# Rotations, normalisation and first loads of a local-attention block ordered anew on an eight-core Trainium2 kernel

## The diff under test

POOL rotates tile 1 as well as tile 0, forms the cosines of tiles 2 and 3, and then the units of tiles 4 to 7; the units of tiles 8 to 15 come one at a time behind the cosines of tiles 4 to 11. From tile 4 on, a cosine also waits for the sines of the tile before it. DVE has no rotation in the projection loop any more. The norms are written into every second place of a wider tile whose other places hold 1e-12; a reduction by maximum over the pairs stands in for the floor, and the reciprocal writes `ss` itself, so that three instructions become two. The queue asks for the mask and the tables when x has landed. The layer norm of tiles 4 to 15 is finished behind the first `take`, tiles 4 to 7 by DVE and 8 to 15 by POOL under a semaphore of their own; PE turns the later groups one step later. DVE waits for the tables ahead of its attention loop and not ahead of its projection loop.

```diff
+LN_POOL = range(8, NT)
...
+                sp.wait_ge(S["x_in"], 16 * (NGR - 1))
                 sp.dma_start(K.valid[:, :], dram["valid"]).then_inc(S["consts"], 16)
                 given.load_tables(sp, S)
...
+            nc.gpsimd.memset(nrm[:, :, :, 1], 1e-12).then_inc(S["floor_set"], 1)
...
-                ln_apply(pool, nc.gpsimd, K, S, 1)
+                ln_apply(pool, nc.gpsimd, K, S, 1, LN_POOL, "ln_y_pool")
...
                     pool.wait_ge(S["unit"], TILE_BASE[L] + i + 1)
+                    if which == 0 and i >= 4:
+                        pool.wait_ge(S["sin_part"], 2 * (TILE_BASE[L] + i))
                     past(pool, S["rot"], TILE_BASE[L] + i - 1)
...
                     cosine(0)
                     sine(nc.gpsimd, 0)
                     cosine(1)
-                    pool.wait_ge(S["cos_part"], TILE_BASE[L] + 1)
-                    pool.wait_ge(S["sin_part"], 2 * TILE_BASE[L] + 2)
-                    nc.gpsimd.tensor_tensor(qk[:, 0], ta[:, 0], tb[:, 0], ALU.add).then_inc(S["rot"], 1)
-                    units(1)
-                    units(2)
+                    sine(nc.gpsimd, 1)
+                    for i in range(2):
+                        pool.wait_ge(S["cos_part"], TILE_BASE[L] + i + 1)
+                        pool.wait_ge(S["sin_part"], 2 * (TILE_BASE[L] + i) + 2)
+                        nc.gpsimd.tensor_tensor(qk[:, i], ta[:, i], tb[:, i], ALU.add).then_inc(S["rot"], 1)
                     cosine(2)
                     cosine(3)
-                    pool.wait_ge(S["inv_norm"], NORM_BASE[L] + NGR)
+                    units(1)
                     for i in range(4, N):
-                        if i + 8 < N:
-                            unit(nc.gpsimd, i + 8)
                         cosine(i)
+                        if i == 4:
+                            pool.wait_ge(S["inv_norm"], NORM_BASE[L] + NGR)
+                        if i + 4 < N:
+                            unit(nc.gpsimd, i + 4)
...
-                ln_vector(dve, nc, K, S, 1)
-                dve.wait_ge(S["consts"], 48)
...
-                    nc.vector.tensor_scalar(nrm4[:, :, :], nrm[:, tiles], 1e-12, None,
-                                            ALU.max).then_inc(S["norm_max"], 1)
+                    nc.vector.tensor_reduce(nrm4[:, :, :], nrm[:, tiles], AX_X, ALU.max).then_inc(S["norm_max"], 1)
                     dve.wait_ge(S["norm_max"], NORM_BASE[L] + g + 1)
-                    nc.vector.reciprocal(nrm4[:, :, :], nrm4[:, :, :]).then_inc(S["norm_over"], 1)
-                    dve.wait_ge(S["norm_over"], NORM_BASE[L] + g + 1)
-                    nc.vector.tensor_scalar(ss[:, tiles], nrm4[:, :, :], 1.0, None, ALU.mult).then_inc(S["inv_norm"], 1)
+                    nc.vector.reciprocal(ss[:, tiles], nrm4[:, :, :]).then_inc(S["inv_norm"], 1)
...
-                dve.wait_ge(S["rope_in"], 32 * (which + 1))
+                if which == 1:
+                    dve.wait_ge(S["rope_in"], 64)
                 if which == 0:
 
                     for i in range(N):
...
                             invert_norms(i // G - 1)
-                        if i == 11:
-                            rotate_sine(1)
-                        elif i == 13:
-                            rotate_sum(1)
+                        if i == 0 and l == 0:
+                            ln_vector(dve, nc, K, S, 1)
+                            ln_apply(dve, nc.vector, K, S, 1, range(4, LN_POOL[0]))
...
                 dve.wait_ge(S["const_b"], 2 + which)
+                if which == 0 and l == 0:
+                    dve.wait_ge(S["consts"], 48)
+                    dve.wait_ge(S["rope_in"], 32)
...
-                if which == 0 and l == 0:
-                    ln_scalar(act, nc, K, S, 1)
...
                         square(i)
+                        if i == 0 and l == 0:
+                            ln_scalar(act, nc, K, S, 1)
...
-                        if l + 1 <= i < NGR:
-                            out_y(i)
+                        if l + 2 <= i < NGR + 1:
+                            out_y(i - 1)
...
-                    if l + 1 <= i < NGR:
-                        turn(L, i)
+                    if which == 0 and l + 2 <= i < NGR + 1:
+                        turn(L, i - 1)
```

More of the change, by code:

```diff
@@ L92, in ln_vector, with ln_apply @@
     nc.vector.reciprocal(K.rstd[:, cut], K.sd[:, cut]).then_inc(S["ln_rstd"], 1)
-def ln_apply(eng, engine, K, S, n):
+def ln_apply(eng, engine, K, S, n, tiles=None, done="ln_y"):
     eng.wait_ge(S["ln_rstd"], n + 1)
-    for i in LN_TILES[n]:
+    for i in tiles or LN_TILES[n]:
         engine.tensor_scalar(K.y[:, i, :], K.x[:, i, :], K.mv[:, i, 0:1], K.rstd_at(i),
-                             ALU.subtract, ALU.mult).then_inc(S["ln_y"], 1)
+                             ALU.subtract, ALU.mult).then_inc(S[done], 1)
 def ln_scalar(act, nc, K, S, n):
@@ L243, in ffn_block @@
         ss = sb("ss", [P, N, 2 * HEADS])
-        nrm = sb("nrm", [P, N, 2 * HEADS])
+        nrm = sb("nrm", [P, N, 2 * HEADS, 2])
         st = sb("st", [P, 2, 2, N, 6])
@@ L515, in invert_norms @@
                     tiles = slice(GN * g, GN * (g + 1))
+                    dve.wait_ge(S["floor_set"], which + 1)
                     dve.wait_ge(S["norms"], NORM_BASE[L] + g + 1)
                     past(dve, S["inv_norm"], NORM_BASE[L] + g)
-                    nc.vector.tensor_scalar(nrm4[:, :, :], nrm[:, tiles], 1e-12, None,
-                                            ALU.max).then_inc(S["norm_max"], 1)
+                    nc.vector.tensor_reduce(nrm4[:, :, :], nrm[:, tiles], AX_X, ALU.max).then_inc(S["norm_max"], 1)
                     dve.wait_ge(S["norm_max"], NORM_BASE[L] + g + 1)
-                    nc.vector.reciprocal(nrm4[:, :, :], nrm4[:, :, :]).then_inc(S["norm_over"], 1)
-                    dve.wait_ge(S["norm_over"], NORM_BASE[L] + g + 1)
-                    nc.vector.tensor_scalar(ss[:, tiles], nrm4[:, :, :], 1.0, None, ALU.mult).then_inc(S["inv_norm"], 1)
+                    nc.vector.reciprocal(ss[:, tiles], nrm4[:, :, :]).then_inc(S["inv_norm"], 1)
                 def unit_and_sine(i):
@@ L757, in root_norms @@
                     act.wait_ge(S["sumsq"], TILE_BASE[L] + GN * (g + 1))
-                    nc.scalar.activation(nrm[:, tiles], ss[:, tiles], ACT.Sqrt).then_inc(S["norms"], 1)
+                    nc.scalar.activation(nrm[:, tiles, :, 0], ss[:, tiles], ACT.Sqrt).then_inc(S["norms"], 1)
                 def out_v(i):
@@ L919, in turn @@
                     if L % DEPTH == 0:
-                        pe.wait_ge(S["ln_y"], 2 * NT * which + G * (g + 1))
+                        if which == 1:
+                            pe.wait_ge(S["ln_y"], 2 * NT - len(LN_POOL) + G * (g + 1))
+                        elif G * g < LN_POOL[0]:
+                            pe.wait_ge(S["ln_y"], G * (g + 1))
+                        else:
+                            pe.wait_ge(S["ln_y_pool"], G * (g + 1) - LN_POOL[0])
                     else:
@@ L1323, in _ @@
                                   ).then_inc(S["c_zero"], 1)
-            pool.wait_ge(S["ln_y"], 2 * NT)
+            pool.wait_ge(S["ln_y"], 2 * NT - len(LN_POOL))
             for k, g in enumerate(GO):
@@ L1556, in turn_next @@
                 if kind == "y":
-                    pe.wait_ge(S["ln_y"], NT + 4 * (k + 1))
+                    pe.wait_ge(S["ln_y"], NT - len(LN_POOL) + 4 * (k + 1))
                 else:
@@ L1739 @@
 w_qkv scaled kt_zero w_o w_mlp exchanged v_zero z_set st_in
-tp ht qkv v_mm squares v_out sumsq qk_out norms norm_max norm_over inv_norm
+tp ht qkv v_mm squares v_out sumsq qk_out norms norm_max floor_set inv_norm
 unit cos_part sin_part o_norm to rot tq tk qt kt scores neg_max exps ptr pt pv row_sum ot wo_mm y_attn
 hid_ones h_first h_first_tp hT_first h_stat h_aggr h_var h_sd h_rstd h_norm h_tp hT w1_mm gelu gate w2_mm y_mlp
-x_first x_in ident_in x_attn x_ffn stored ln_stat ln_aggr ln_var ln_sd ln_rstd ln_y
+x_first x_in ident_in x_attn x_ffn stored ln_stat ln_aggr ln_var ln_sd ln_rstd ln_y ln_y_pool
 c_w c_in c_zero c_bias c_tp c_turned c_qkv c_biased c_cos c_sin c_rot c_hi c_qs c_ks c_lo c_v
```

## What the kernel has to compute

```python
def l2norm(t): return t / jnp.clip(jnp.linalg.norm(t, axis=-1, keepdims=True), 1e-12)
def _layer(x, ...):                     # 8 heads of 64, windows of 64
    q, k, v = split(shift_token(x) @ wqkv)
    q, k = rotary_xpos(l2norm(q) * qs, l2norm(k) * ksc)
    x = x + local_attention(q, k, v) @ wo
    h = layernorm(shift_token(x)) * lg + lb
    a, g = split(h @ w1 + b1)
    return x + (a * gelu(g)) @ w2 + b2
ffn = lambda x: _layer(_layer(x, ...), ...)          # DEPTH = 2
x = x + 0.5 * ffn(layernorm(x))
x = x + causal_attention(layernorm(x))
x = x + 0.5 * ffn(layernorm(x))
```

## Where the time went without the edit

| | us |
|---|---|
| time, median of 3 runs (lowest, highest) | 840.98 (836.37, 841.57) |
| the profiled execution's own time | 842.31 |
| its span on the slowest cores, 0 and 1 | 840.3 |
| spans of cores 2 to 7 | 831.6, 827.3, 830.6, 828.8, 824.9, 835.1 |
| granted clock, cores 0 to 7 | 0.869, 0.876, 0.902, 0.914, 0.911, 0.911, 0.914, 0.903 |
| busy on core 1: PE, DVE, ACT, POOL | 686.2, 602.0, 464.2, 209.6 |
| core 1, layer 1: starts of the row maxima in three steps | 170.50, 177.55, 183.40 |
| core 1, layer 2: starts of the row maxima in the last steps | 386.32, 393.38, 399.74, 406.56, 413.39 |
| core 1, granted clock in 120 to 148 and in 330 to 397 | 1.00, 0.81 |

### One profiled run, no edit

One profiled execution on the slowest core, in us unless ns is written; L12 is line 12 of the kernel. 1 busy time (PEld: TensorE's weight loads), 2 busy tenths in 40 slices (PEclk: granted clock), 3 DMA queues, 4 the chain that ended last, 5 costly groups with the idle time before them and its releaser, 6 DMA issues. The chain is left out here.

```text
span 840.3 us, 14973 instructions; the slowest of 8 cores (824.9 to 840.3 us)
## 1 busy us (share of the span) xinstructions
PE 686.2 (82%) x5529; PEld 453.1 (54%) x5529; DVE 602.0 (72%) x1124; ACT 464.2 (55%) x1189; POOL 209.6 (25%) x123
## 2 busy tenths in 40 slices
PE   3695688898999579999989378599999996676685
PEld 1242477777554247888856265355555543364363
DVE  2598899986659989999555879677777602763763
ACT  1472577786447357777733134555656684273473
POOL 0476663320004787332000311000000001220210
PEclk9697799999999777888868778889999997888887
DMA  6200422221010012222100220000000000040020
GB/s 184 82 0 1 116 77 77 78 77 39 1 26 0 0 51 77 76 78 77 51 1 1 67 82 0 1 1 1 1 1 1 1 1 1 1 117 19 20 77 10
DMA packets 27016, 33.05 MB, mean 39 GB/s; under 512 B 8424, under 2 KB 15808, under 8 KB 26688
## 3 DMA queue, kind: packets, MB, share of 16 engines
q1 hardware_dynamic: 26944, 32.09, 13.5%
HBM read 11.96 MB, written 0.20 MB: 14 GB/s over the span
## 5 line engine op out<-in xcount | busy, mean ns | idle before, releaser
L1438 DVE TENSOR_REDUCE c_mparts<-c_ps 128x1 f32<-128x512 f32 (+2 forms) x192 | 118.7, 654 | 35.9 <-PE c_ps L1622 20.2
L840 ACT ACTIVATE sS<-ps,mx 128x128 f32<-128x128 f32 x304 | 106.8, 375 | 62.1 <-DVE mx L571 62.1
L1530 ACT ACTIVATE c_pr<-c_ps 128x768 f32<-128x768 f32 (+2 forms) x128 | 93.4, 770 | 55.9 <-PE c_ps L1637 47.9
L336 DVE TENSOR_TENSOR tb<-qk,rs 128x512 f32<-128x512 f32 x60 | 109.0, 1858 | 3.0 <-POOL qk L456 3.0
L937 PE MATMUL ps<-wqkv,sS 128*128 128x512 f32 x152 | 80.5, 661 | 28.9 <-ACT pt L771 19.0
L432 POOL TENSOR_TENSOR ta<-qk,rc 128x1024 f32<-128x1024 f32 x32 | 84.0, 2626 | 79.2 <-DVE qk L506 79.2
L327 POOL TENSOR_TENSOR qk<-qk,ss 128x1024 f32<-128x1024 f32 x32 | 64.7, 2048 | 103.8 <-DVE ss L523 103.8
L1622 PE MATMUL c_ps<-c_kT,c_qmT 128*128 128x512 f32 (+2 forms) x192 | 82.5, 459 | 5.2 <-DVE c_vv L1355 3.0
L1637 PE MATMUL c_ps<-c_qT,c_kT 128*128 128x384 f32 (+2 forms) x256 | 70.4, 361 | 2.6 <-ACT c_qT L1520 1.7
L1003 PE MATMUL ps<-ident,sS 128*128 128x128 f32 x304 | 53.9, 308 | 19.2 <-ACT sS L840 16.4
L571 DVE TENSOR_REDUCE mx<-ps 128x4 f32<-128x512 f32 x76 | 48.6, 680 | 27.5 <-PE ps L989 27.5
(11 more groups left out here) (180 smaller groups left out, 1426.5 us busy)
## 6 DMA issues: line engine op xcount, KB each, us to landing
vs<-v SPq DMA_DIRECT2D x38, 256.0 KB, 2.3
ve<-v SPq DMA_DIRECT2D x76, 128.0 KB, 2.4
wqkv<-in_wqkv SPq DMA_DIRECT2D x4, 768.0 KB, 5.4
w<-in_w SPq DMA_DIRECT2D x4, 341.0 KB
x_tok<-in_x SPq DMA_DIRECT2D x4, 256.0 KB, 9.6
ta<-in_local_mask SPq DMA_DIRECT2D x1, 1024.0 KB, 9.8
rs<-in_rope_s SPq DMA_DIRECT2D x1, 1024.0 KB, 11.7
wo<-in_wo SPq DMA_DIRECT2D x4, 256.0 KB, 5.8
```

The lines of the kernel that those rows point to most:

```text
L336: engine.tensor_tensor(tb[:, i % 2, z * INNER:(z + 1) * INNER].rearrange("p (h a d) -> p h a d", a=2, d=DH // 2)[:, :, ::-1, :], half, sin ...
L840: nc.scalar.activation(prob[:, p, s, :], ps[:, 2 + z, j * P:(j + 1) * P], ACT.Exp, bias=mx[:, p, s:s + 1], accum_out=rsum[:, p, s:s + 1]). ...
L1438: nc.vector.tensor_reduce(mparts[:, n % 2, HG * j + h, part:part + 1], ps[:, max_bank(unit), 0:width], AX_X, ALU.max).then_inc(S["c_max"], 1)
L1530: nc.scalar.activation(pr[:, step % 2, 2 * pair:2 * pair + 2, off:], ps[:, 2 * (unit % 2):2 * (unit % 2) + 2, off:QW], ACT.Exp, scale=floa ...
```

## Measured

New time over old: 0.9389, so faster.

| | before | after |
|---|---|---|
| time, median (lowest, highest), us | 839.69 (836.37, 841.57), 4 runs | 787.89 (786.67, 788.72), 4 runs |
| ratio, 95% interval | | 0.9389 (0.9358 to 0.942) |
| spans of the eight cores in one run, us | 824.9 to 840.3 | 776.7 to 786.2 |
| granted clock, lowest and highest core | 0.869, 0.914 | 0.918, 0.930 |

The account below looks back on a forecast made before the run. Bounds: the first take's wait for the sine table, DVE's stall and POOL's chain in the projection loops, sines beside POOL's cosine in the attention loops. Terms 21 + 3 + 7 + 1 = 32 us gave 809 us, range 798 to 822.

Parts of the forecast that it names:

- the attention loop: Both layers' attention loops: sine contention goes in every step, gaining about 3 us in one layer and 1 in layer 2.
- Loop step, size of the long steps: Attention loop: eight steps with a unit take 7.3 us (cosine 2.7, unit 1.95, sum and sines 2.5), last four 5.85.
- Loop step, clock: Attention loop of layer 2: only 1 us gained, since the slow core's steps took 6.82 us without contention at clock 0.81.
- Start: Before the first take: x lands at about 13 and the first take starts at 16, 12 us earlier.
- Projection loop: POOL's chain of some 34 us puts first maxima near 71, some 21 us earlier including the start; layer 2 gains 7.
- The way to slower: Late tables hold POOL's chain, DVE starves in eight unit steps, slow cores' clock falls: about 850 us; chance of slower 0.02.

## Looking back

### Why the prediction went the right way and fell short by 20 us

The prediction said faster, by 32 us, to 809 us, with a range of 798 to 822. It was 51.8 us and 787.9 us, below the range. The step that failed is the attention loop: 4 us were forecast for both loops together, and they gave 22.2 (means of cores 0 to 3; 22.7 on core 1, from which the forecast was made). That is 18 of the 20 us. The way was forecast rightly, and the mechanism too, that a cosine beside the sines costs the loop; the step's length after the change was mis-sized.

- **Main cause of the outcome.** The largest part of the gain is one new wait: POOL's cosine of a tile waits for DVE's sines of the tile before. Before, the cosine ran beside the sines, the pair of sines took 3.46 us, and a step of the attention loop 7.05. With the wait alone added to the kernel before, the pair took 1.28, eleven of fourteen steps 5.86, and the kernel 814.3 instead of 838.5 us. With the wait alone taken out of the changed kernel it took 808.9 instead of 787.9: 24 us in one setting, 21 in the other. With the old start put back (mask and tables asked for right behind x, and the first take again behind the tables and the layer norm's inverse deviations) the kernel took 799.0, 11 us more. With tile 1 rotated by DVE again the first maxima of the two layers came 2.5 and 2.8 us later. The rest of what the stages up to the first maxima gained, 6.0 us in layer 1 and 5.0 in layer 2, is left for the units of tiles 8 to 11 (some 7.5 us of POOL's time, in the attention loop now) and for the shorter inverse norms; neither was tried by itself.
- **Loop step, size of the long steps.** The prediction had eight steps of 7.3 us in a loop, from a cosine of 2.7, a unit of 1.95 and 2.5 for sum and sines one behind the other. These terms add up to 7.15 and not to 7.3. The round was made of these parts, in the order cosine, sum, unit, sines, but it took 6.58 us: the cosine takes 2.37, and the 2.7 had been read where it ran into the sines, which is what the wait removes (2.36 stood in the same trace, in the projection loop). And the eight steps were counted as long from the first, while the round of POOL and DVE first uses up what DVE had been waiting for PE (1.40, then 0.61 us, then nothing). On core 7 the steps between the row maxima were 5.87, 5.85, 5.97, 6.58, 6.59, 6.59, 6.81, 6.59, and 5.85 to 5.86 from there on. That is 86.0 us from the second maxima to the last where eight steps of 7.3 and six of 5.85 give 93.5: some 5.7 us are the length of a step, eight times 0.7, and some 2 the three short ones (an estimate from these rows).
- **Loop step, clock.** For layer 2 the prediction forecast 1 us and not 3, since it took over the 6.82 us which core 1's last steps had at a granted clock of 0.81. On cores 3 and 6 of the same run that stretch was at 1.00 and those steps took 5.86 to 5.88. After the change the loop ran at 1.00 on core 1 too, and took 85.9 us instead of 99.6. What one execution's clock did to two of its cores was taken over to the changed kernel. In other executions of the kernel before the lower clocks lay elsewhere (0.875 and 0.878 on cores 4 and 5 in one of 843.29 us), or no core was below 0.902 (in one of 834.78). The rows behind this (windows, 330 to 397 before on core 1 and on core 3, then 290 to 350 after on core 1; us, busy us of PE, PEld, DVE, ACT, POOL, clock, DMA share, GB/s):

```profile
330.00:397.00 67.00, 67.00 (x901) 58.02 (x900) 66.65 (x98) 50.82 (x206) 25.00 (x10) 0.81 0.28 80
...
330.00:397.00 67.00, 59.95 (x924) 49.54 (x915) 65.74 (x99) 51.14 (x204) 22.96 (x9) 1.00 0.26 76
```

```profile
290.00:350.00 60.00, 58.38 (x922) 48.97 (x920) 56.02 (x98) 51.09 (x200) 35.99 (x14) 1.00 0.28 81
```

  PE was busy in the whole of the 67 us at 0.81, which lies between the levels of 1.2 and 2.4 GHz, and in 59.95 of 67 and 58.38 of 60 us at 1.00, the upper level. Why cores 0 and 1 lost the upper level before and core 1 did not after was not tried and stays open. It matters for the metric: behind the loops core 0 took 427.1 us and core 3 418.7 before, 419.3 and 418.5 after. The prediction had no term for this, and in the means of cores 0 to 3 it gave another 3 us.
- **Start.** "x at about 13 and the first take at 16, 12 us earlier" became 13.79 and 16.13 on core 1, 11.8 us earlier. In the mean of eight cores the first take came 9.1 us earlier, since the prediction had read the core on which x landed last. It was right that the start counts in full: 10.1 us lost at the first maxima with the old start were 11.1 us of time. With the tables alone asked for right behind x, x landed 3.7 us later in the mean of eight cores.
- **Projection loop.** POOL's chain was forecast to last 34 us from 34 and to put the first maxima near 71. On core 7 it lasted from 35.03 to 69.01, and they came at 70.09. Start and projection loop of layer 1 together, forecast at 21 us, gave 23.4 on core 1 and 18.6 in the mean of cores 0 to 3. The 7 us of layer 2 were 7.8. Both terms rest on naming POOL's chain as the next bound, and that held.
- **The way to slower** (late tables, more starving, a lower clock) did not come: POOL waited for inverse norms and not for tables at 35.03, the sines took 3.00 us in the steps with a unit where they had taken 3.46, and in the profiled execution no core's mean clock was below 0.918.

The mechanism under all of it is that DVE and POOL take turns when both read two operands from SBUF. The Trainium skill, page "SBUF — State Buffer", section "Who interferes with whom", states that a DVE instruction with two SBUF inputs contends with a GpSimd instruction that reads SBUF. The same page, section "Summary: rules for kernel authors", states that the second to issue is blocked until the first has finished. This case's rows of single pairs agree: 3.46 us beside a cosine and 1.29 alone for the two sines. Where POOL ran a chain of units they do not: a sine waited out units that started after it, as the last section shows. The section "Who interferes with whom" also states that a DVE instruction with at most one SBUF input stays clear of GpSimd outside the 2-port modes; the takes (PSUM and SBUF) agree, 1.16 to 1.23 us inside POOL's run and 1.21 to 1.23 outside it, and so do the maxima, 1.28 beside a cosine.

### What to carry to other kernels

Look in the timeline for an instruction whose duration has two values, find what runs on the other engine in the longer one, and try an order that puts it beside work from PSUM: here one more wait on an engine with time to spare gave 21 to 24 us. When such an overlap goes, take the durations without contention for both engines into the sum, and let the ring use up the waiting of the next bound before it is counted as lost. Read a stretch's clock, and the landing of the first loads, on several cores before a step's length at a low clock is carried over to the changed kernel.

### What the runs showed of the hardware

- A DVE instruction with two operands in SBUF can wait out a whole chain of POOL's units, and not only the unit that runs when it is issued. Before, DVE's pair of sines was issued at 64.52, 0.14 us behind the first of four units of 1.87 us each, and took 8.47; after, it was issued at 63.23, inside the first unit of a chain that ended at 69.01, and took 6.93. All eight cores show this in both layers, before and after. POOL's line in the kernel before, core 1:

```profile
64.38 7.47 POOL L327 TENSOR_TENSOR qk<-qk,ss 128x1024 f32<-128x1024 f32 x4
```

- It is not always so. With tile 1 rotated by DVE, a pair of sines issued at 68.06, inside the third of four units, took 4.26 us, and the four units 7.92 instead of 7.5: the first sine ended at 70.02, 1.75 us before the chain did. Before, a pair issued at 87.02 beside two cosines took 5.51 and the cosines 5.09 instead of 4.74, and there too the first sine ended long before the chain did (89.78 and 91.97). What decides between the two cases was not tried and stays open. The lines, core 2 of the kernel with tile 1 by DVE:

```profile
63.85 7.92 POOL L328 TENSOR_TENSOR qk<-qk,ss 128x1024 f32<-128x1024 f32 x4
```

```profile
68.06 4.26 DVE L337 TENSOR_TENSOR tb<-qk,rs 128x512 f32<-128x512 f32 x2
```

- When both start within 0.02 us of each other DVE goes first: in the step shown above the unit and the sum start at 104.44, the sum takes its usual 1.21 and the unit 2.97.
- Requests issued behind x in the same queue can delay x. With 2.5 MB of mask and tables asked for right behind it (on core 0 from 6.88 to 15.3 us, x's last request having been issued by 4.73), x landed at 19.42 instead of 14.10 there, at 21.31 instead of 13.79 on core 1, and no later on core 7 (14.26 and 14.79).
